# Layer 1's first keys as eight tiles with a semaphore each, queries first, constants waited for behind the maxima

### Which function is being tuned?

```python
b, h, w, c = x.shape
n = h * w                      # 4096 tokens an image
xf = x.reshape(b, n, c)
f = xf @ Wf + bf               # keys, 32 channels
g = xf @ Wg + bg               # queries, 32 channels
hh = xf @ Wh + bh              # values
scores = jnp.einsum('bnd,bmd->bnm', g, f)
attn = jax.nn.softmax(scores, axis=-1)
o = jnp.einsum('bnm,bmc->bnc', attn, hh)
o = o @ Wo + bo
out = gamma * o + xf
```

### Which lines change?

The queries of chunk 0 are loaded first. The first image's keys for the maxima follow as eight transfers of one tile each, each with a semaphore of its own, and TensorE waits for tile r only in step r of the first eight. The wait of TensorE and VectorE for the four constant fills of GpSimd moves from ahead of the maxima to behind them. The other images' keys are loaded as before.

```diff
+NO_IMAGE = "first"
...
+        part_loaded = [sem(f"part_loaded{j}") for j in range(PER_IMAGE)]
...
-            load_keys_max(0)
             load_queries(0, 0)
+            for j in range(PER_IMAGE):
+                sp.dma_start(f_max[0:SPLIT, j, :].bitcast(F32), f_d[j]).then_inc(part_loaded[j], 16)
             load_queries(1, 1)
...
                 if r == 0:
                     pe.wait_ge(g_loaded[par], 16 * (half + 1))
-                    if keys is not None:
-                        pe.wait_ge(fmax_loaded, 16 * (keys + 1))
+                    if keys is not None and keys is not NO_IMAGE:
+                        pe.wait_ge(fmax_loaded, 16 * keys)
+                if keys is NO_IMAGE and r < PER_IMAGE:
+                    pe.wait_ge(part_loaded[r], 16)
...
-            pe.wait_ge(const_ok, 4)
             pe.sem_inc(hi_done, DEPTH)
...
             for r in range(KEYS):
-                scores_max(0, 0, 0, r, 0)
+                scores_max(0, 0, 0, r, NO_IMAGE)
             spread_max(0)
+            pe.wait_ge(const_ok, 4)
...
-            dve.wait_ge(const_ok, 4)
             for r in range(KEYS):
                 reduce_max(0, r)
+            dve.wait_ge(const_ok, 4)
```

### What does the profiler show before the change?

One profiled execution on the slowest core, in us unless ns is written; L12 is line 12 of the kernel. 1 busy time (PEld: TensorE's weight loads), 2 busy tenths in 40 slices (PEclk: granted clock), 3 DMA queues, 4 the chain that ended last, 5 costly groups with the idle time before them and its releaser, 6 DMA issues. The chain is left out here.

```text
span 4691.5 us, 79419 instructions
## 1 busy us (share of the span) xinstructions
PE 4396.0 (94%) x24320; PEld 3132.4 (67%) x24320; DVE 3877.0 (83%) x7295; ACT 3348.8 (71%) x5828; POOL 3675.9 (78%) x3476
## 2 busy tenths in 40 slices
PE   5899999999999999999998799999999999999998
PEld 3556565656565656565655578878878778878887
DVE  4999989999999999999998477777777777777775
ACT  5898988898989888989885255555555555555555
POOL 4898989898989898989897366667666676766666
PEclk7999999999999999999999799999999999999999
DMA  2011111111111111111101400040001300040000
GB/s 82 25 37 47 36 46 37 48 35 48 35 49 34 49 34 49 34 49 34 49 28 43 128 22 16 19 116 25 22 22 42 93 22 20 21 121 22 15 19 19
DMA packets 139268, 198.15 MB, mean 42 GB/s; under 512 B 18346, under 2 KB 106388, under 8 KB 138644
## 3 DMA queue, kind: packets, MB, share of 16 engines
q1 hardware_dynamic: 138900, 193.76, 13.0%
HBM read 114.02 MB, written 79.69 MB: 41 GB/s over the span
## 5 line engine op out<-in xcount | busy, mean ns | idle before, releaser
L1294 POOL TENSOR_TENSOR pl<-probs,ph 128x512 fp32r<-128x512 f32 x1024 | 1322.8, 1292 | 646.2 <-PE ps_o L1404 323.1
L748 POOL TENSOR_TENSOR dec<-dt,rates 128x384 f32<-128x384 f32 x1536 | 1514.8, 1017 | 244.3 <-ACT dt L634 188.7
L1497 ACT ACTIVATE ph<-ps_s 128x512 fp32r<-128x512 f32 x1024 | 613.6, 599 | 904.2 <-PE ps_s L1387 897.1
L1509 DVE TENSOR_REDUCE part_max<-ps_m 128x1 f32<-128x512 f32 x1024 | 687.7, 688 | 393.9 <-PE ps_m L1370 393.9
L1396 PE MATMUL ps_o<-ph,vh 128*128 128x512 f32 x2048 | 812.4, 397 | 18.0 <-ACT o_ch L1483 17.7
L1396 PE MATMUL ps_o<-ph,vl 128*128 128x512 f32 x2048 | 805.6, 393 | 0.0
L1538 DVE TENSOR_TENSOR ps_a<-probs,ps_a 128x512 f32<-128x512 f32 x992 | 681.3, 687 | 40.9 <-ACT probs L1499 35.4
L1404 PE MATMUL ps_o<-pl,vh 128*128 128x512 f32 x2048 | 635.0, 391 | 0.0
L1499 ACT ACTIVATE probs<-ps_s 128x512 f32<-128x512 f32 x1024 | 606.8, 593 | 0.0
L906 DVE SCALAR_TENSOR_TENSOR psS<-u,bc,psS 128x384 f32<-128x384 f32 x1024 | 597.7, 612 | 1.2
L915 DVE SCALAR_TENSOR_TENSOR y_tok<-psS,bc,y_tok 128x384 f32<-128x384 f32 x960 | 552.5, 605 | 4.5
(11 more groups left out here) (166 smaller groups left out, 7669.3 us busy)
## 6 DMA issues: line engine op xcount, KB each, us to landing
values_d<-hid SPq DMA_DIRECT2D x64, 512.0 KB, 4.3
xf<-in_x_dram SPq DMA_DIRECT2D x128, 128.0 KB
xb<-in_x_dram SPq DMA_DIRECT2D x128, 128.0 KB
residual_d<-xb SPq DMA_DIRECT2D x32, 512.0 KB, 2.7
vh<-values_d SPq DMA_DIRECT2D x32, 512.0 KB, 7.3
vl<-values_d SPq DMA_DIRECT2D x32, 512.0 KB, 9.4
res<-residual_d SPq DMA_DIRECT2D x32, 512.0 KB, 3.3
out_dram<-res SPq DMA_DIRECT2D x128, 128.0 KB
```

The costliest lines, as they stand in the source:

```text
L748: last = nc.gpsimd.tensor_tensor(dec[:, q % RING, j - 1, :], dt[:, par, d, token_of(d, j), :], rates[:, d, n, :], ALU.mult)
L1294: nc.gpsimd.tensor_tensor(pl[:, m % DEPTH, :], probs[:, m % DEPTH, :], ph[:, m % DEPTH, :].bitcast(F32), ALU.subtract).then_inc(pl_ok, 1)
L1497: nc.scalar.activation(ph[:, m % DEPTH, :], ps_s[m % 2][:, :], ACT.Exp).then_inc(ph_ok, 1)
L1509: nc.vector.tensor_reduce(part_max[:, qt, kc:kc + 1], ps_m[r % 2][:, :], AX.X, ALU.max).then_inc(max_out, 1)
```

### How long did it take before?

| | before |
|---|---|
| time, median of 3 runs | 4693.17 us (4692.69 to 4695.27) |
| the profiled execution: its own time | 4693.32 us |
| the profiled execution: span | 4691.5 us |
| mean granted TensorE clock | 0.979 |
| TensorE busy | 4396.0 us (94%) |
| VectorE busy | 3877.0 us (83%) |
| layer 1's first load issued (keys for the maxima) | at 2615.36 us |
| first product for the maxima | at 2626.09 us |
| first scores of the first chunk | at 2656.80 us |

### What did the forecast say?

Bound: a chain of TensorE work, opened in layer 1 by query transfer and maxima. Maxima ending 6.4 us earlier (5.7 to 7.1), less the clock's part, gave about 5.5 us gain: 4687.7 us, range 4684.0 to 4691.3.

### Faster or slower?

Run time stayed within half a per cent, down by 0.14%.

The changed kernel took 4686.59 us (median of 20 runs, 4682.06 to 4692.15), the kernel before 4693.21 us beside it (20 runs, 4687.48 to 4700.16). The ratio is 0.9986, with a 95% interval of 0.998 to 0.9993: 6.6 us faster, 3.3 to 9.4 us by the interval.

The account below looks back on a forecast made before the run.

Parts of the forecast that it names:

- The start: Layer 1's opening: the first maximum needs 192 + 192 KB and comes at about 2619.0, 7.1 us earlier.
- The pace of the tiles: Layer 1's maxima: tiles 0.63 to 1.0 us apart against 0.79 a step cost 0 to 1.4 us by the eighth.
- The clock: TensorE loop behind the maxima: half clock takes back part of 6.4 us, leaving a gain of about 5.5 us.
- the first case: Clock in layer 1 rises as long after the start as before, 34.7 us after the first maximum; all 6.4 us stay.
- The slower rival: Layer 1's thin opening keeps half clock 15 us longer; loop loses 10.7 us against 6.4 gained, 4697.5 us; slower 0.02.

### Why was the prediction right, and which step of it missed?

**The main cause.** Layer 1 opens with 32 row maxima that nothing overlaps. Before, TensorE could not start them until all 1536 KB of the first image's keys and the queries queued behind them had landed: the first product stood 10.73 us behind the layer's first load. With the queries first, the keys in eight tiles of 192 KB and the constants waited for later, it stands 3.16 us behind, and the first scores 35.10 us behind for 41.44, so 6.34 us earlier. The timed runs show 6.6 us (3.3 to 9.4). No one part does it, and no two of them. Moving the wait alone left the first scores at 41.68 us; the moved wait and queries first, with one load of keys, gave 41.20; tiles and the moved wait, but queries behind the tiles, 40.10; tiles and queries first, but the wait for the fills still ahead, 39.07. These positions are of one trace each, and the timed runs of these kernels can't be told from the kernel before; only the whole change is clear of noise in time. Each part takes away one of three things that would otherwise end last: the keys' last byte, the queries behind them, and the last fill.

**The start.** I put the first product 7.1 us earlier, from 3.3 us, the median landing time of the 512 KB residual loads; that row does not say that nothing was queued ahead of them. It came 7.57 us earlier: the 192 KB of queries landed 2.4 us behind their issue and the first tile 2.7 us. The trace of before had a nearer row: its 32 loads of queries, 192 KB each, landed after 2.4 us in the median. The Trainium skill, "DMA: Bandwidth & Descriptors", Anatomy of one DMA — SWDGE (gpsimd) path, fits a transfer issued from GpSimd as about 2.0 us fixed plus its bytes over 436 GB/s, which makes an estimate of 2.45 us for 192 KB. The load here is issued from SyncE, and its 2.4 us in the trace lie close to that.

**The pace of the tiles.** I allowed 0 to 1.4 us of loss by the eighth tile, 0.7 in the middle, as a race of 0.63 to 1.0 us a tile against 0.79 us a step. The whole maxima lost 1.11 us (7.57 us earlier at the first product, 6.46 at the last reduction), inside the bounds, but in another shape. (By its own rates the upper bound is 1.5 us, seven times 0.21.) The second tile landed 1.6 us behind the first, outside the 0.63 to 1.0 us assumed, and the second step waited 0.82 us for it. The six tiles behind it came 0.77 us apart, and the steps ran at 0.82 us each up to the eighth, close to their own pace; what is left of the loss is mainly the 0.06 us a pair told below.

**The clock: the step that missed.** I set out two cases for its rise from 1.2 to 2.4 GHz: 34.7 us behind the first product as before, with nothing lost, or at the old time, with 3.2 us lost. I took off 0.9 us, between the two. The traces speak for the first case, with a scatter of some 3 us. In all seven (before, changed, and five variants that leave out parts of the change or add products for TensorE) the clock rose 34.8 to 37.7 us behind the first product and 4.1 to 6.5 us behind the first scores, but anywhere from 40.5 to 48.0 us behind the layer's first load. So the rise moves with the opening. Whether it goes by the maxima or by the dense loop behind them the traces can't tell, as the first product and the first scores stand 30.0 to 31.9 us apart in all of them. The loop of the kernel before ran at half clock for 4.1 us and that of the changed kernel for 5.8, which by half is 0.8 us given back, near the 0.74 us by which the gain had shrunk at the second chunk. But kernels that open as late as before (the wait moved alone, or queries first with one load) had 6.3 and 6.4 us, and their second chunk's diagonals came 97.7 and 97.3 us behind the first load, for 96.5 before and 90.9 changed. So the 0.8 us lie within the scatter of single executions and are not shown to be a price of the change. My allowance of 0.9 us came near them by luck. The Trainium skill, "TensorE: Matmul & The Clock Gate", Part 1: The HAM clock gate, says that an idle array is held at 1.2 GHz and that activity lifts this. The traces bear that out, and they also show that this opening, with TensorE busy for 26.3 of the 31.9 us from the first product to the first scores, didn't lift it.

**The slower rival.** A thin opening that holds the clock down 15 us beyond the old rise did not come: the clock rose 4.7 us earlier behind the first load.

**The sum.** 5.5 us forecast, 6.34 us at the first scores and 6.6 us in the timed runs. The start was better than assumed by 0.5 us, the maxima lost 0.4 us more than the 0.7 us in the middle of my range, and the 0.9 us taken off for the clock are not shown to be lost. The errors partly cancel. Measured against the other 33 runs of the kernel before, 4691.90 us, the gain in time would be 5.3 us. What stays open is the rest of layer 1: from the first scores to the end of the span it took 2034.7 to 2039.5 us in the seven traces, and nothing here says why. That scatter is nearly as large as the effect, so the gain was read from positions in the traces and only confirmed by 20 timed runs of each kernel.

### What carries over to other kernels?

Where a stage opens with a chain that nothing overlaps, cut its first load to what the first instruction needs, put the operand that all steps need first in the queue, and then look at every other wait ahead of the first instruction: here moving the wait for the constants was worth nothing while the keys were one load, and 4.0 us once they were cut and the queries came first. Price such a change by distances from a common event, since a part alone may show nothing: here the three parts (the moved wait, the queries first, the tiles), left out one at a time, cost 4.0, 5.0 and 6.1 us of 6.3. For a gain of 0.14%, single executions that scatter by 0.3% say nothing.

### What did the runs show of the hardware that was not expected?

- A further semaphore wait ahead of a product goes with a longer step even when its transfer has long landed. With tiles and queries first but the wait for the fills put back, the first eight steps also wait for a tile each. From the second pair on they ran 1.64 us apart, with 0.27 us idle ahead of each pair, and those behind them 1.58 us apart with 0.18 us. The kernel with the queries behind the tiles showed the same two paces, though its last tile had landed over 2 us earlier. That the wait itself costs this 0.06 us is concluded from its being the only difference in the program between these steps.
- The clock can fall while TensorE works: with products that nothing reads added ahead of the maxima it was 1.00 from 2615 us on and fell at 2624.6, in the midst of the maxima, after 4 us in which TensorE was busy for 2.55. In the six traces without them it fell 2.9 to 5.3 us behind the last product of layer 0 (2.9 before, 5.0 after).
- A transfer's landing depends strongly on the queue ahead of it: 192 KB landed in 2.4 us with nothing ahead, in 5.45 us when issued behind 1536 KB in eight tiles (3.7 us after the first of them), and in 10.28 us when issued 0.4 us after 1536 KB in one load. Counted from the first load's issue the last two are 9.1 and 10.7 us.
